# A two-layer attention and feed-forward kernel: values rounded to fp8 by clip and ratio, one-column scales moved from VectorE to GpSimd, and all engine orders written anew

## The chip, the cores and the metric

The kernel runs on the 8 cores of one Trainium2 chip, each with its own share of the batch and with no exchange between cores. The metric is the time of one execution in microseconds of device time, taken on the slowest core. TensorE is called PE here, VectorE DVE, ScalarE ACT, GpSimd POOL and SyncE SP, as in the profile.

## The reference, cut to what matters

The input is 32 sequences of 64 tokens with 256 features. Four blocks follow each other, each on the layer norm of the running sum and each added back to it: (a) cross attention with 32 heads in 8 groups, (b) a feed-forward block of hidden width 1024 with quantised activations, (c) a recurrence with decaying sums (WKV) against the context, (d) a feed-forward block of hidden width 1024 in fp8.

```
x = x + xattn(layernorm(x), ctx, mask, w_q, w_k, w_v, w_o, b_o)            # a
h = silu(bit_linear(x', w_gate)) * bit_linear(x', w_up)                    # b, x' = layernorm(x)
x = x + bit_linear(rms_norm(h, ln_weight), w_down)
x = x + wkv(w, u, k=layernorm(x), v=ctx)                                   # c
g = gelu(qdot(x', w_gating[0])) * qdot(x', w_gating[1])                    # d, x' = layernorm(x)
x = x + qdot(g, w_linear)                                                  # qdot casts both sides to fp8 e4m3
```

`bit_linear` rounds its activations to 127 steps of the row's largest absolute value and its weights to -1, 0, 1 times their mean absolute value. `rms_norm` needs the mean square of each row of h. In block d the product g is cast to fp8 before the last product.

## The kernel before

Each core has 256 tokens in two tiles of 128 (t = 0, 1), tokens on the partitions. Everything is written out once for each tile: a function in the code issues the instructions of one step of one tile on one engine, and at the end of each engine's section stands the list of calls, by hand, that is this engine's order. Engines wait for each other by semaphores that count up, so within an engine an instruction that waits holds all that is listed behind it. SP issues all weight loads at the start in one fixed sequence (L246 to L259). Nothing in the loads changes.

The steps that matter here, by their names:

- Weights. `w_add_columns`, `w_round` and `w_signs` (ACT) make the ternary weights of block b; `w_mean` (DVE) their scales. `w_clip` and `w_at_least_one` (DVE), `w_beyond` (ACT) and `w_join` (POOL, L321, 24 pieces of 256 columns) make the fp8-rounded weights of block d: near = w clipped to plus or minus 128 in fp8, ratio = max(|w|/128, 1) in fp8, and w8 = near times ratio in bf16. This is work that no tile waits for until block d, and it is strewn between the other steps.
- Block b. `a_sum` (L1055), `statistics`, `mean_and_variance`, `variance` and `root` (POOL, L287) give the layer norm; `b_scale`, `b_factor` and `b_integers` the rounded input. `b_scales` (L1086, L1087) makes the two dequantisation scales of gate and up, one column each, which `b_silu` (ACT) and later steps need. `b_gated` (L1112) writes h. `b_squares` (ACT) sums the squares of each half, `b_rms_scale` (L1099) and `b_mean_square` (L1093, L1096) turn them into the mean square, and `b_rms` on POOL takes its root (L330, `pow`) and one product (L331). `b_weigh` multiplies h by the norm's weight, one half on POOL (L326) and one on DVE (L1118); `b_largest` (L1122), `b_hidden_scale` (L1130), `b_hidden_inverse`, `b_hidden_factor` and `b_hidden_integers` (L1141) round the hidden values. PE turns them (`b_turn_hidden`), ACT copies them (`b_take_hidden`), PE multiplies (`b_down`) and `b_sum` (L1145) adds.
- Block c. `normalise` (L990), `c_turn` (PE), `c_key` (L1151), the exponentials on ACT, two scans for each tile (L1159, L1169), a reciprocal (L1181) and some products on DVE and POOL, `c_turn_back` (PE), `c_sum` (L1193).
- Block d. `normalise(t, "d")`, `d_turn` (PE), `d_take` (ACT, fp8), `d_up` (PE, L648), `d_gelu` (ACT, L894), `d_gated` (DVE, L1197, bf16). Then g is rounded to fp8's precision while it stays bf16, by four DVE steps: `d_powers` (L1206) keeps the exponent bits, `d_constants` (L1210) makes of them a large constant, `d_put_on` (L1213) adds it and `d_take_off` (L1216) takes it off again. Tile 0 goes in one piece of 1024 columns, tile 1 in two of 512. `d_down` (PE, L658), `d_out` (ACT, L898) and `d_sum` (L1219) end the tile, and SP stores it.
- Matmuls on zeros (`keep_clock`, L398, two for each call of `clock_...`) fill gaps of PE.

## Time and profile before

| what | value |
| --- | --- |
| median of 3 runs | 88.0 us (87.22 to 89.49) |
| the profiled execution's own time | 88.4 us |
| its span on the slowest core (core 1) | 86.9 us |
| spans of the other cores | 84.0 to 85.4 us |

The profile shows the slowest core. All times of instructions count from the start of its span; the 1.5 us between its span and its time lie around it. A line such as "L1130 ... bs<-bs 128x1" is a DVE, ACT, PE or POOL instruction of that line of the kernel, written tile first, with partitions x elements.

### The profile page before, as it was taken

Reading aid. Unit: us, or ns where it says so; the run is one execution under the profiler, and the core shown is the slowest. Engines: PE = TensorE matmul, PEld = TensorE weight load, DVE = VectorE, ACT = ScalarE, POOL = GpSimd, SP = SyncE. Lnnn points to the kernel's source line nnn. Section 1 sums busy time; section 2 is a strip of 40 time slices with the busy share of each in tenths; the row PEclk is TensorE's granted clock in tenths of the full one; section 3 lists DMA queues with packets and bytes.
Section 4 is the critical chain, followed back from the end, with each engine's and each line's share of the span. In section 5 each row is a group of like instructions: output and inputs, shape, how many; then the busy total and the mean of one; then the engine's idle time right before and its main releaser. Section 6 shows DMA issues by size and latency. Waiting matters only on the chain.

```text
span 86.9 us, 1620 instructions; the slowest of 8 cores (84.0 to 86.9 us)
## 1 busy us (share of the span) xinstructions
PE 62.3 (72%) x496; PEld 34.4 (40%) x496; DVE 67.2 (77%) x171; ACT 51.4 (59%) x88; POOL 43.0 (49%) x70
## 2 busy tenths in 40 slices
PE   1489958979549999996986969760319959693360
PEld 1046724544136585443432425240114328462220
DVE  0214046999489979997999799789999999999910
ACT  0520477974999999949989969565040048240110
POOL 6604000008200799993588759997306406995000
PEclk9999999999955555589999999999655899999855
DMA  0989999999999950000000000000000000000011
GB/s 2 225 133 242 279 279 347 313 332 393 290 310 366 317 202 25 0 0 0 8 4 0 0 0 0 0 0 0 0 0 4 0 0 8 0 0 0 0 60 60
DMA packets 2746, 9.12 MB, mean 105 GB/s; under 512 B 433, under 2 KB 1330, under 8 KB 1970
## 3 DMA queue, kind: packets, MB, share of 16 engines
q1 hardware_dynamic: 2304, 8.82, 33.0%
q10 hardware_dynamic: 434, 0.20, 0.8%
q8 instruction: 4, 0.07, 0.3%
q14 instruction: 4, 0.03, 0.1%
HBM read 8.75 MB, written 0.26 MB: 104 GB/s over the span
## 4 chain that ended last, share of the span: by engine, by line
DVE 29%; PE 21%; DMA 19%; issue 11%; ACT 6%; POOL 6%; SPq 4%; DVEq 0%; POOLq 0%
DMA raw<-in_w_up 19%; PE bank L398 5%; PE bank L564 4%; DVE soft L1197 3%; PE bank L548 3%; DVE late L1181 3%; POOL bs L330 3%; ACT tern L830 2%; PE bank L529 2%; PE bank L658 2%; DVE soft L1213 2%; POOL w L321 2%; DVE b_h L1112 2%; DVE late L1159 1%; ACT L894 1%
## 5 line engine op out<-in xcount | busy, mean ns | idle before, releaser
L398 PE MATMUL bank<-zeros 128*128 128x512 bf16 x76 | 24.1, 448 | 2.7 <-POOL half L270 1.8
L321 POOL TENSOR_TENSOR w<-w_near,w_ratio 128x256 bf16<-128x256 fp8e4 x24 | 16.8, 723 | 17.5 <-DVE w_ratio L1072 17.5
L398 PEld LDWEIGHTS bank<-zeros 128*128 128x128 bf16 x76 | 8.1, 112 | 11.3 <-issue 7.5
L830 ACT ACTIVATE tern<-raw 128x2048 bf16<-128x2048 f32 x3 | 5.7, 1915 | 1.8 <-DMA raw<-in_w_up 1.3
L1039 DVE TENSOR_TENSOR soft<-soft 128x512 f16<-128x512 f32 x8 | 5.6, 730 | 1.4 <-ACT soft L822 1.4
L841 ACT ACTIVATE tern<-raw 128x1024 bf16<-128x1024 f32 x6 | 6.2, 1056 | 0.0
L848 ACT ACTIVATE w_ratio<-raw 128x1024 fp8e4<-128x1024 f32 x6 | 6.2, 1048 | 0.0
L981 DVE BATCH_NORM_STATS2 a_st<-x_all 128x6 f32<-128x256 f32 x2 | 0.9, 427 | 6.1 <-DMA x_all<-in_x 6.1
L822 ACT ACTIVATE soft<-bank,pad_col 128x512 f32<-128x512 f32 x8 | 5.1, 689 | 0.0
L1025 DVE TENSOR_REDUCE nmx<-bank 128x8 f32<-128x512 f32 x8 | 5.0, 675 | 0.0
L658 PE MATMUL bank<-w,soft 128*128 128x256 bf16 x16 | 2.9, 341 | 3.0 <-POOL w L321 1.6
L1067 DVE TENSOR_SCALAR w_near<-raw 128x1024 fp8e4<-128x1024 f32 x6 | 4.5, 748 | 0.5 <-DMA raw<-in_w_gating 0.5
L595 PE MATMUL bank<-tern,b_qT 128*128 128x512 bf16 x16 | 3.9, 378 | 1.1 <-ACT b_qT L851 1.1
L315 POOL TENSOR_SCALAR raw<-raw,winv 128x512 f32<-128x512 f32 x4 | 4.6, 1157 | 0.0
L891 ACT ACTIVATE d_xT<-bank 128x256 fp8e4<-128x256 f32 x2 | 0.8, 384 | 6.4 <-PE bank L631 6.4
L548 PE MATMUL bank<-vbd,soft 128*128 128x18 bf16 x96 | 3.2, 176 | 1.8 <-DVE soft L1039 1.8
L548 PEld LDWEIGHTS bank<-vbd,soft 128*128 128x128 bf16 (+1 forms) x96 | 3.4, 108 | 2.6 <-issue 2.5
L898 ACT CAST d_o<-bank 128x256 bf16<-128x256 f32 x2 | 0.7, 372 | 6.2 <-PE bank L658 6.2
L837 ACT ACTIVATE raw<-raw,winv 128x1024 f32<-128x1024 f32 x4 | 4.4, 1159 | 0.0
L338 POOL TENSOR_TENSOR late<-late,ctxT 128x256 f32<-128x256 f32 x2 | 2.1, 1046 | 4.7 <-DVE late L1174 4.7
L648 PE MATMUL bank<-d_xT,w 128*128 128x128 fp8e4 x64 | 3.9, 219 | 0.7 <-POOL w L321 0.7
L617 PE MATMUL bank<-cf,b_c 128*128 128x128 f32 x4 | 1.1, 374 | 4.5 <-DVE b_c L990 4.5
(154 smaller groups left out, 159.9 us busy)
## 6 DMA issues: line engine op xcount, KB each, us to landing
raw<-in_w_gating SPq DMA_DIRECT2D x2, 1024.0 KB, 17.2
raw<-in_w_gate SPq DMA_DIRECT2D x1, 1024.0 KB, 13.9
raw<-in_w_up SPq DMA_DIRECT2D x1, 1024.0 KB, 16.3
raw<-in_w_down SPq DMA_DIRECT2D x1, 1024.0 KB, 19.6
raw<-in_w_linear SPq DMA_DIRECT2D x1, 1024.0 KB, 25.2
lnw<-in_ln_w SPq DMA_DIRECT2D x1, 512.0 KB, 25.8
...
```

The costliest lines, as they stand in the source:

```text
L315: G.tensor_scalar(w_rnd[:, 2, part], raw[:, 2, part], winv[:, 2:3], ROUND, ALU.mult, ALU.add)._wait_ge(E["w_inv"], 3).then_inc(E["w_rnd2"], 1)
L321: G.tensor_tensor(w8[:, w, part], w_near[:, w, part], w_ratio[:, w, part], ALU.mult)._wait_ge(E["w_top"], 2 * w + h // 4 + 1).then_inc(E[" ...
L398: mm(bank[at][:], zeros[:, 0:P], zeros[:], start=True, stop=True)
L548: last = mm(bank[3 + t][:, j * 18:(j + 1) * 18], part[:, t, c, here], vbd[:, t, v, g, :, :].rearrange("p b d -> p (b d)"), start=(part is ...
L658: last = mm(bank[3 + t][:, 0:D], d_y[:, t, c, :], wl8[:, c, :], start=(c == 0), stop=(c == HC - 1))
L822: A.activation(probs[:, t, c, :], score_bank(TILES * G4 + n)[:], ACT.Exp, bias=pad_col[:, t:t + 1], scale=SCALE)._wait_ge(E["a_st"], n + 1 ...
L830: A.activation(tern[:, w, :], raw[:, w, :], ACT.Abs, accum_out=asum[:, w:w + 1])._wait_ge(E[loaded], 16).then_inc(E["w_abs"], 1)
L841: A.activation(w_half(tern, w, h), w_half(w_rnd, w, h), ACT.Sign, bias=-ROUND)._wait_ge(E[("w_rnd", "w_rnd", "w_rnd2")[w]], (2 * w + h + 1 ...
L848: A.activation(w_ratio[:, w, part], raw8[:, w, part], ACT.Abs, scale=1.0 / E4_TOP, saturate=False).then_inc(E["w_far"], 1)
L1025: V.tensor_reduce(nmx[:, t, c * 8:(c + 1) * 8], score_bank(i)[:].rearrange("p (r m) -> p r m", m=S), X, ALU.max, negate=True)._wait_ge(E[" ...
L1039: V.tensor_tensor(p_low[:, t, c, :], probs[:, t, c, :], p_high[:, t, c, :], ALU.subtract)._wait_ge(E["a_exp"], t * G4 + c + 1).then_inc(E[ ...
L1067: V.tensor_scalar(w_near[:, w, part], raw8[:, w, part], -E4_TOP, E4_TOP, ALU.max, ALU.min, saturate=False).then_inc(E["w_clip"], 1)
```

## The change

Three things are changed.

1. Block d's rounding. The four DVE steps are replaced by the method that the weights already use: `d_clip` (DVE) writes g clipped to plus or minus 128 in fp8, `d_beyond` (ACT) writes |g|/128 in fp8, and `d_join` (DVE) computes max(ratio, 1) times near and writes bf16.
2. `b_scales`, `b_rms_scale` and `b_mean_square`, ten instructions on one column, are issued by POOL in place of DVE. Their formulas and semaphores stay.
3. The order of calls on PE, ACT, DVE and POOL is another one throughout.

```diff
-        d_buf = soft[:, TILES * HID:].bitcast(BF16).rearrange("p (k t c n) -> p k t c n", k=4, t=TILES, n=P)
-        d_g, d_a, d_p, d_m = (d_buf[:, k] for k in range(4))
-        d_t, d_y = d_p, d_a
+        d_buf = soft[:, TILES * HID:2 * TILES * HID].bitcast(BF16).rearrange("p (k t c n) -> p k t c n", k=2, t=TILES, n=P)
+        d_g, d_a = d_buf[:, 0], d_buf[:, 1]
+        d_y = d_a
+        d_eight = soft[:, 2 * TILES * HID:2 * TILES * HID + HID].bitcast(FP8).rearrange("p (k t c n) -> p k t c n", k=2, t=TILES, n=P)
+        d_near, d_ratio = d_eight[:, 0], d_eight[:, 1]
...
+            def b_scales(t):
+                pool.wait_ge(E["w_scale"], 2)
+                G.tensor_scalar(bs[:, t, 4:5], wsc[:, 0:1], bs[:, t, 1:2], 1.0 / Q_MAX, ALU.mult, ALU.mult)._wait_ge(E["b_dq"], t + 1)
+                G.tensor_scalar(bs[:, t, 5:6], wsc[:, 1:2], bs[:, t, 1:2], 1.0 / Q_MAX, ALU.mult, ALU.mult).then_inc(E["b_cu"], 1)
...
@@ ScalarE
+            def d_beyond(t, h):
+                act.wait_ge(E["d_a"], 2 * t + D_PARTS[t][h + 1] // 4)
+                part = slice(D_PARTS[t][h], D_PARTS[t][h + 1])
+                A.activation(d_ratio[:, t, part, :].rearrange("p c n -> p (c n)"), d_a[:, t, part, :].rearrange("p c n -> p (c n)"),
+                             ACT.Abs, scale=1.0 / E4_TOP, saturate=False).then_inc(E["d_far"], 1)
@@ VectorE
-            def d_powers(t, h):
-                V.tensor_scalar(part_of(d_p, t, h).bitcast(U16), part_of(d_a, t, h).bitcast(U16), 0x7F80, None,
-                                ALU.bitwise_and)._wait_ge(E["d_a"], 2 * t + D_PARTS[t][h + 1] // 4).then_inc(E["d_p"], 1)
-            def d_constants(t, h):
-                V.tensor_scalar(part_of(d_m, t, h), part_of(d_p, t, h), 2.0 ** -6, 24.0, ALU.max, ALU.mult)._wait_ge(E["d_p"], t + h + 1).then_inc(E["d_m"], 1)
-            def d_put_on(t, h):
-                V.tensor_tensor(part_of(d_t, t, h), part_of(d_a, t, h), part_of(d_m, t, h), ALU.add)._wait_ge(E["d_m"], t + h + 1).then_inc(E["d_t"], 1)
-            def d_take_off(t, h):
-                V.tensor_tensor(part_of(d_y, t, h), part_of(d_t, t, h), part_of(d_m, t, h), ALU.subtract)._wait_ge(E["d_t"], t + h + 1).then_inc(E["d_y"], 1)
+            def d_clip(t, h):
+                V.tensor_scalar(part_of(d_near, t, h), part_of(d_a, t, h), -E4_TOP, E4_TOP, ALU.max, ALU.min,
+                                saturate=False)._wait_ge(E["d_a"], 2 * t + D_PARTS[t][h + 1] // 4).then_inc(E["d_clip"], 1)
+            def d_join(t, h):
+                dve.wait_ge(E["d_clip"], t + h + 1)
+                V.scalar_tensor_tensor(out=part_of(d_y, t, h), in0=part_of(d_ratio, t, h), scalar=1.0, in1=part_of(d_near, t, h),
+                                       op0=ALU.max, op1=ALU.mult)._wait_ge(E["d_far"], t + h + 1).then_inc(E["d_y"], 1)
...
@@ the list of calls on VectorE, block d
+            normalise(1, "d", d_x)
+            w_clip(2, 1)
             d_gated(0, 0)
...
@@ the list of calls on GpSimd, block c
             root(0, "c")
...
             w_join(1, 6)
+            w_join(1, 7)
+            w_join(2, 0)
+            root(1, "c")
```

`b_rms_scale` and `b_mean_square` move as `b_scales` does. On ACT the new calls stand as `d_gelu(1, 0)`, `d_beyond(0, 0)`, `d_beyond(1, 0)`, `d_gelu(1, 1)`, `d_beyond(1, 1)`. On PE, `a_turn_heads(1)` and `a_output(1)` stand earlier, with one pair of filler matmuls ahead of `a_output(1)` in place of ten matmuls in a row; in block d, the filler between the two `d_up` is gone and three pairs stand behind the last `d_up` (`clock_out` twice, `clock_end(0)`), and one more between the two `d_down`. On ACT, `w_keep` is called in the attention block in place of behind `b_take_hidden(0, 1)`.

The end of DVE's program in the kernel before, from tile 1's layer norm of block d on (`a_x` is the normalised input, `w_ratio` weight rounding, `soft` holds g and its rounding):

```order
L1072 TENSOR_SCALAR w_ratio<-w_ratio 128x1024
L1197 TENSOR_TENSOR soft<-bank,soft 128x512
L990 TENSOR_SCALAR a_x<-x_all,d_mv,d_rs 128x256
L1197 TENSOR_TENSOR soft<-bank,soft 128x512
L1206 TENSOR_SCALAR soft<-soft 128x1024
L1210 TENSOR_SCALAR soft<-soft 128x1024
L1213 TENSOR_TENSOR soft<-soft 128x1024
L1216 TENSOR_TENSOR soft<-soft 128x1024
L1197 TENSOR_TENSOR soft<-bank,soft 128x512
L1206 TENSOR_SCALAR soft<-soft 128x512
L1197 TENSOR_TENSOR soft<-bank,soft 128x512
```

The same place now, up to the last step of the rounding:

```order
L1026 TENSOR_SCALAR a_x<-x_all,d_mv,d_rs 128x256
L1103 TENSOR_SCALAR w_near<-raw 128x1024
L1216 TENSOR_TENSOR soft<-bank,soft 128x512 x2
L1225 TENSOR_SCALAR soft<-soft 128x1024
L1216 TENSOR_TENSOR soft<-bank,soft 128x512
L1225 TENSOR_SCALAR soft<-soft 128x512
L1230 SCALAR_TENSOR_TENSOR soft<-soft 128x1024
L1216 TENSOR_TENSOR soft<-bank,soft 128x512
L1225 TENSOR_SCALAR soft<-soft 128x512
L1230 SCALAR_TENSOR_TENSOR soft<-soft 128x512 x2
```

Three roundings of four steps became three of two (L1225, L1230), tile 1's first gated half moved ahead of tile 0's join, and tile 1's layer norm with a weight clip moved ahead of the first gated half.

POOL's program from tile 1's root of block b (`b_rs`) to the root of tile 0's mean square (`bs<-bs,half`), before (`w` is a weight join, `b_hw` the weighing of h, `raw` a weight rounding):

```order
L287 TENSOR_TENSOR b_rs<-b_ve,half 128x1
L321 TENSOR_TENSOR w<-w_near,w_ratio 128x256
L326 TENSOR_TENSOR b_hw<-b_h,lnw 128x512
L315 TENSOR_SCALAR raw<-raw,winv 128x512
L326 TENSOR_TENSOR b_hw<-b_h,lnw 128x512
L330 TENSOR_TENSOR bs<-bs,half 128x1
```

And now:

```order
L289 TENSOR_TENSOR b_rs<-b_ve,half 128x1
L345 TENSOR_SCALAR bs<-bs 128x1
L341 TENSOR_SCALAR bs<-wsc,bs 128x1
L342 TENSOR_SCALAR bs<-wsc,bs 128x1
L308 TENSOR_SCALAR keep<-keep,wkeep 128x2x64 x2
L323 TENSOR_TENSOR w<-w_near,w_ratio 128x256
L317 TENSOR_SCALAR raw<-raw,winv 128x512
L328 TENSOR_TENSOR b_hw<-b_h,lnw 128x512
L351 TENSOR_SCALAR bs<-bs 128x1
L328 TENSOR_TENSOR b_hw<-b_h,lnw 128x512
L354 TENSOR_SCALAR bs<-bs 128x1
L332 TENSOR_TENSOR bs<-bs,half 128x1
```

Five one-column instructions stand in this stretch that were DVE's, and the two of `keeps` (L308), which stood in block c; the weight rounding went ahead of both weighings.

POOL's program in block c and d now, from tile 0's root of c to tile 1's root of d:

```order
L289 TENSOR_TENSOR c_rs<-c_ve,half 128x1
L323 TENSOR_TENSOR w<-w_near,w_ratio 128x256 x3
L289 TENSOR_TENSOR c_rs<-c_ve,half 128x1
L357 TENSOR_TENSOR late<-late,ctxT 128x256 x2
L289 TENSOR_TENSOR d_rs<-d_ve,half 128x1
L323 TENSOR_TENSOR w<-w_near,w_ratio 128x256 x3
L289 TENSOR_TENSOR d_rs<-d_ve,half 128x1
```

Before, the two of `keeps`, two joins and one product stood between the roots of c, and nothing between the roots of d; the eight joins of the last weight stood behind them.

## Rows read from the trace of the kernel before

**Rows 1.** Span and mean granted TensorE clock of the slowest core.

```profile
core 1: 86.9 us, clock 0.853
```

**Rows 2.** The page's part 1: busy time, share of span, instructions.

```profile
PE 62.3 (72%) x496; PEld 34.4 (40%) x496; DVE 67.2 (77%) x171; ACT 51.4 (59%) x88; POOL 43.0 (49%) x70
```

**Rows 3.** The chain that ended last: start us, us, what.

```profile
5.15 16.33 DMA raw<-in_w_up
...
82.03 1.88 PE bank L658 x8
...
84.34 0.42 DVE x_all L1219
```

**Rows 4.** Timeline of ACT: start, us, line, tiles, count, idle before.

```profile
32.15 3.23 ACT L837 ACTIVATE raw<-raw,winv 128x1024 f32<-128x1024 f32 x3
...
45.28 1.05 ACT L848 ACTIVATE w_ratio<-raw 128x1024 fp8e4<-128x1024 f32 x1
...
71.08 1.28 ACT L894 ACT_TABLE_LOAD   x1
72.38 0.60 ACT L894 ACTIVATE soft<-bank 128x512 bf16<-128x512 f32 x1
```

**Rows 5.** Timeline of PE: attention's output products, and tile 0's of block d.

```profile
31.39 2.05 PE L564 MATMUL bank<-tail,att 128*128 128x256 f32 x4
...
38.79 1.13 PE L564 MATMUL bank<-tail,att 128*128 128x256 f32 x4
...
71.64 1.95 PE L648 MATMUL bank<-d_xT,w 128*128 128x128 fp8e4 x32
```

**Rows 6.** The page's part 2: granted TensorE clock in 40 slices of 2.17 us, in tenths.

```profile
PEclk9999999999955555589999999999655899999855
```

**Rows 7.** Timeline of POOL in blocks b, c and d.

```profile
43.74 1.27 POOL L326 TENSOR_TENSOR b_hw<-b_h,lnw 128x512 f32<-128x512 f32 x1 [1.22 <-DVE b_h L1112]
44.99 1.13 POOL L315 TENSOR_SCALAR raw<-raw,winv 128x512 f32<-128x512 f32 x1
...
48.14 1.05 POOL L330 TENSOR_TENSOR bs<-bs,half 128x1 f32<-128x1 f32 x1 [0.63 <-DVE bs L1096]
...
51.23 1.32 POOL L330 TENSOR_TENSOR bs<-bs,half 128x1 f32<-128x1 f32 x1 [1.05 <-DVE bs L1096]
52.62 0.19 POOL L331 TENSOR_TENSOR bs<-bs 128x1 f32<-128x1 f32 x1
52.76 2.43 POOL L321 TENSOR_TENSOR w<-w_near,w_ratio 128x256 bf16<-128x256 fp8e4 x4
55.17 0.43 POOL L335 TENSOR_SCALAR bs<-bs,wsc 128x1 f32<-128x1 f32 x1
55.57 0.71 POOL L287 TENSOR_TENSOR c_rs<-c_ve,half 128x1 f32<-128x1 f32 x1
56.28 1.66 POOL L306 TENSOR_SCALAR keep<-keep,wkeep 128x128 f32<-128x128 f32 x2
```

**Rows 8.** Timeline of DVE in blocks b, c and d.

```profile
52.05 1.21 DVE L1122 TENSOR_REDUCE bs<-b_hw 128x1 f32<-128x1024 f32 x1
...
53.82 0.20 DVE L1130 TENSOR_SCALAR bs<-bs 128x1 f32<-128x1 f32 x1
...
58.19 0.48 DVE L1145 SCALAR_TENSOR_TENSOR x_all<-bank,bs,x_all 128x256 f32<-128x256 f32 x1 [0.38 <-PE bank L612]
...
69.83 0.32 DVE L990 TENSOR_SCALAR a_x<-x_all,d_mv,d_rs 128x256 f32<-128x256 f32 x1
...
70.40 0.69 DVE L1067 TENSOR_SCALAR w_near<-raw 128x1024 fp8e4<-128x1024 f32 x1
...
73.98 0.68 DVE L1197 TENSOR_TENSOR soft<-bank,soft 128x512 bf16<-128x512 f32 x1
...
80.40 0.49 DVE L1210 TENSOR_SCALAR soft<-soft 128x512 bf16<-128x512 bf16 x2
80.80 0.75 DVE L1213 TENSOR_TENSOR soft<-soft 128x512 bf16<-128x512 bf16 x2
```

304 lines of the change are left out of this document (146 added, 158 removed).

## The prediction

> **What bounds the kernel now.** I read the spans first: core 1 ends last, with 86.9 us of span [rows 1], so its trace is the one to work in. Its profiled execution took 88.4 us, 1.5 us more than the span; the median of the three runs shown is 88.0 us. The busy table comes next: DVE is the busiest engine with 67.2 us, ACT and POOL have room over the whole [rows 2]. But no engine bounds all of it, so I read the chain of waits from its start and split the span in five.
>
> Until 21.5 us the chain is one transfer, the up weights [rows 3]. Nothing in the change touches the loads. From there ACT works without a gap until tile 1's heads are turned, with the weight steps as its filler [rows 4]. From about 40 us the chain is nearly all DVE, apart from two short visits to POOL for the roots of the mean square. Block c (58 to 70 us) is DVE alone. Block d is DVE's gating and rounding, then a last product of 1.88 us, a copy and an add that ends at 84.34 + 0.42 = 84.76 [rows 3]. The output's store takes the other 2.1 us of the span.
>
> I use three marks of the trace: tile 1's `b_hidden_scale` at 53.82 (mark 1), tile 0's `normalise` of block d at 69.83 (mark 2), and the end at 84.76 [rows 3, 8].
>
> **Prices.** Both DVE steps on whole tiles that are new have near relatives. `d_clip` is a clip that writes fp8, as the weight clip of 1024 columns in 0.69 us, some 0.61 to the next start [rows 8]. I take 0.60 for 1024 columns and 0.35 for 512. `d_join` reads two tensors. The nearest rows are the reduction of 1024 columns in 1.21 and the gating of 512 in 0.68 [rows 8]; I take 1.15 and 0.65. Bounds: half of that, as the two-tensor steps on bf16 (0.75 for two of 512, [rows 8]), and 1.5 times, as the join of weights on POOL takes longer than any DVE row. `d_beyond` on ACT is the same function on the same number of columns as the weights' ratio, 1.05 for 1024 [rows 4]; 0.6 for 512, as the gelu of 512 [rows 4].
>
> Of the four steps they replace, two constants of 512 columns took 0.49 together and two additions of 512 took 0.75 [rows 8]. So these steps were already quick, and the clip is not quicker than either of the first two. The gain is that four steps become two. The Trainium skill (DVE: opcode table, instruction layouts, handler registers and perf-mode slots; section Perf-mode slots) says that a one-source step reaches four elements a cycle only if input and output are both 2 bytes wide, that one with an fp8 stream reaches two, and that a two-source step needs 16-bit operands for two. It speaks against this change: both new steps fall to a slower slot. The weight clip's 0.61 for 1024 columns agrees. By the rule and by the rows the sum is the same here, 1.15 for the join; if the join ran at the two-a-cycle rate, the end would come 0.8 us sooner.
>
> A one-column step on DVE costs 0.1 to 0.2 us of its time; ten go, so 1.5 us. On POOL I have for one column 0.19 (a product), 0.43 (a scale with two operands) and 1.05 to 1.32 (a root) [rows 7]. The moved steps are of the second kind, so 0.43 each; the ends 0.19 and 1.32 I keep for the range.
>
> **Up to mark 1.** Before, tile 1's output product ran at 38.79 in 1.13 us, behind ten filler matmuls; tile 0's took 2.05, since the clock was at half, 1.2 GHz, from 24 to 37 us [rows 5, 6]. Now two filler matmuls stand ahead of it. It waits for ACT's copy of the turned heads. ACT's exponentials end near 31.9; behind them stand now two ratios (0.95 to the next start), two copies, `w_keep` and two roundings (3.23 for three, [rows 4]): 1.9 + 0.6 + 0.2 + 2.1 gives 36.6. With 0.3 us of handover and 1.13 or 1.92 for the product it ends at 38.0 to 38.9; I take 38.4, against 39.94. That is 1.5 us won. But DVE now does tile 0's last norm steps, a weight maximum and two weight clips (0.6 each) before the first gated half, all behind `a_sum(1)`: 5.1 us in sum, so that half starts at 43.5, against 42.98. ACT's own list is as long as before up to `b_take(0)`: one ratio more (0.95) for one wait of 1.2 less.
>
> Then POOL decides. From 38.4: tile 1's variance 1.4 later, root 0.7: 40.5. Scale 0.43, wait to 41.0 for `b_scale(1)`, two scales 0.86: 41.9. Keeps 1.66, join 0.61, weight rounding 1.13: 45.3. Weighing 1.27, mean square 0.43, weighing 1.27, mean square 0.43: 48.7. Root 1.05: 49.7; before it ended at 49.19 [rows 7]. DVE would be there at 49.2, so it waits. Then product 0.19, two joins 1.2, four one-column steps 1.7: 52.9; root 1.05: 54.0. DVE's own path (scale and inverse 0.3, reduction 1.15, factor and scaled maximum 0.35, two roundings 0.9, two weight maxima 1.25) takes 3.95 from 49.75 and comes at 53.7. Mark 1 at 54.0, +0.2. So the time that DVE gives up here comes back as waits for POOL; what is left over are fillers already done: one clip and two maxima that stood behind mark 1 or beside it.
>
> **Mark 1 to mark 2.** Before: 16.0 us. Now rounding of tile 1, `b_sum(0)`, statistics: 2.75. Then POOL makes tile 0's root of block c (0.7), three joins (1.8; before, two joins and the two keeps), and tile 1's root (0.7). DVE has `c_key(0)` and then stands still at `normalise(1, "c")` until 5.95 us after the mark, at about 59.95. From `b_sum(1)` at 58.19 to mark 2 the trace has 11.64 us of DVE without a gap [rows 8]. Of these `b_sum(1)` and the statistics of tile 1, 1.0 us, now come before, and tile 1's quotient, 0.35, comes in: 11.0. So mark 2 is at 70.95, +1.1. The cover that is gone is the stretch in which POOL's joins ran behind DVE's work: without that stand of 1.1 us mark 2 would be at 69.8. The table of the exponentials is now loaded behind the last `b_take_hidden`, 1.28 us as at 71.08 [rows 4]; it ends before `c_key(0)` does and costs nothing.
>
> **Mark 2 to the end.** Let N be mark 2. Gelu of tile 0 starts at N + 2.55 as before, held by its table load [rows 4]. Tile 1's variance is ready at N + 1.7. POOL had three joins behind tile 0's root and is free at about that time; root 0.8, `normalise` 0.32: N + 2.9. Here DVE idles 0.8 us that it used before. Weight clip 0.6, two gated halves 1.3: N + 4.8. Clip of tile 0: 5.4. Gated 6.05, clip 6.4. ACT's `d_beyond(0, 0)` ran from 5.3 to 6.35, so the join starts at 6.4 and ends at 7.55. Gated 8.2, clip 8.55, joins 9.2 and 9.85. Before, the last product started at 82.03, N + 12.2, and all eight matmuls were left, at half clock: 1.88 us [rows 3, 6]. Now the first four run during the last join, and PE has had `d_down(0)` and filler until just before, so four are left at full clock: 0.55. Copy, add, handovers: 0.9. End at N + 11.35 against N + 14.93: 3.6 us won, 2.35 in DVE's list and 1.25 behind it, of which some 0.8 is the clock.
>
> Sum: 70.95 + 11.35 + 2.1 = 84.4 of span, and with 1.5 us around it 85.9 us. That is 2.5 us under the profiled execution and 2.1 us (2.4%) under the median.
>
> **Rivals.** (1) POOL becomes the bound and the kernel slower. Nine one-column steps stand on its list between tile 1's root of block b and mark 1, and each waits for the one before. The same root took 1.05 and 1.32 us [rows 7], depending on what DVE ran beside it. If every one-column step costs over 0.86, the nine add 3.9 us and the time passes 89.8; at 1.0 it is 91.0. For it: POOL's root takes that long on one column. Against: 0.43 and 0.19 on the very kind of step. The Trainium skill (GPSIMD Engine Reference, Key points) says that POOL shares its SBUF interfaces with VectorE and contends with steps that read two SBUF tensors; by it the weighing on DVE just beside would stretch them, which is this rival. No row shows it for a scale.
>
> (2) The clock is at half when tile 0's `d_up` runs. PE stands idle about 6 us between `c_turn(1)` and `c_turn_back(0)`, as before, but eight filler matmuls follow in place of twelve. The 32 matmuls took 1.95 [rows 5]; doubled, DVE gets its gated halves up to 1.5 us later: 87.4. For it: the clock came back at 68 us, near the end of the filler [rows 6]. Against: the filler ran at half rate, 3.4 us of work still.
>
> (3) My two stands at POOL don't come, as one-column steps take 0.2 and joins hide: mark 1 at 53.0, mark 2 at 69.2, time 84.2.
>
> (4) The end gives nothing: ACT, with three more steps among its gelus, holds the joins, for instance by table loads of 1.28 between absolute value and gelu. Three loads, partly hidden, give 88.3. Against: the weights' ratios ran between silu steps without a load.
>
> **How the numbers follow.** Forecast 0.58, own range 84.8 to 87.1; rival 1 0.10 at 91.0; rival 2 0.12 at 87.4; rival 3 0.15 at 84.2; rival 4 0.05 at 88.3. 2% is about what a measurement of this kernel can tell from no change, so the bounds are 86.2 and 89.8. Faster: rival 3 and 0.37 of the forecast's 0.58, 0.52. Slower: most of rival 1, 0.08. Same: 0.40. The range from 84.0 to 88.8 leaves out rival 1 and a little on the other side.
>
> **What would show it.** In the profile of the changed kernel: the last product of the kernel starts with four of its matmuls done and its last four take about 0.5 us at full clock; the join of 1024 columns near 1.15, `d_beyond` near 1.05; the granted clock in the last slices at 1.0; a wait of DVE for POOL's `c_rs` of about 1 us near 59 us, and one for `d_rs` of some 0.8; one-column steps of POOL near 0.4. Wrong would be: one-column steps over 0.8 on POOL, table loads between the last gelus, a late `a_output(1)` (after 39.5), or PE at half clock in `d_up`.

## The result

The changed kernel takes 90.08 us (median of 4 runs, 89.50 to 90.66) against 88.75 for the kernel before beside it (4 runs). The ratio is 1.029, 95% interval 1.015 to 1.043: slower, though the interval leaves open whether by more than 2%. The prediction had 85.9 us. Its profiled execution took 90.66 us; core 7 ends last with a span of 89.1 us.

The page of the kernel after, parts 1 and 2 (busy time, and the granted TensorE clock in 40 slices):

```profile
PE 63.6 (71%) x496; PEld 35.1 (39%) x496; DVE 67.3 (76%) x155; ACT 53.5 (60%) x91; POOL 46.5 (52%) x80
...
PEclk9999999999955555556999999579975555999999
```

The total of DVE hardly moved and ACT's grew by 2.1 us [rows 2], and the clock stays at its full level in the last slices, where it fell before [rows 6]. The chain's part of the page names the change that counts. For the kernel before:

```profile
DVE 29%; PE 21%; DMA 19%; issue 11%; ACT 6%; POOL 6%; SPq 4%; DVEq 0%; POOLq 0%
```

and for the kernel after:

```profile
POOL 25%; DMA 23%; issue 13%; DVE 13%; PE 13%; SPq 5%; ACT 3%; POOLq 0%; DVEq 0%
```

POOL went from 6% of the chain to 25%. In the chain of core 7, step by step, that is one stretch from 27 to 56.8 us: weight rounding, bias, joins, keeps, weighing, and the new one-column steps (L341 to L354) between them, up to DVE's hidden scale of tile 1 (L1149). Some of its lines:

```profile
29.27 0.69 POOL raw L317
29.96 1.12 POOL x_all L294
31.08 1.71 POOL raw L317 x2
...
44.14 2.08 POOL keep L308 x2
...
47.48 1.70 POOL b_hw L328
...
54.20 0.86 POOL bs L351
...
55.23 0.91 POOL bs L354
...
56.22 0.56 POOL bs L332
...
56.81 0.23 DVE bs L1149
```

The chain alone doesn't prove that POOL bound all of this stretch. It also runs through pieces called "issue" (1.53 us up to 38.59, 1.11 up to 42.02) in which POOL's own timeline has it waiting for DVE's variance:

```profile
38.60 0.61 POOL L289 TENSOR_TENSOR b_rs<-b_ve,half 128x1 f32<-128x1 f32 x1 [1.57 <-DVE b_ve L1023]
...
42.03 0.59 POOL L289 TENSOR_TENSOR b_rs<-b_ve,half 128x1 f32<-128x1 f32 x1 [1.14 <-DVE b_ve L1023]
```

To place the time I took these marks in every core's timeline: the landing of the up weights (start of ScalarE's sum over them), `a_sum(1)`, the first `b_gated`, `b_hidden_scale(1)` (mark 1), `normalise(0, "d")` (N, mark 2), and the end of the last add. The stages between them, medians over the 8 cores of one profiled execution, in us; the column "us" is the median of all runs. In some executions the cores of a die run at a lower clock and the time is longer; the ratios leave these out. The kernels ran on several chips, each beside the kernel before, so the ratios compare, the medians only roughly; for "none" no ratio is on record.

| kernel | to a_sum(1) | to b_gated | to mark 1 | to N | to the end | us | ratio (95%) |
|---|---|---|---|---|---|---|---|
| before | 17.95 | 3.01 | 10.84 | 16.01 | 14.39 | 88.75 | |
| after | 18.08 | 5.02 | 11.12 | 17.85 | 12.25 | 90.08 | 1.029 (1.015 to 1.043) |
| e1 | 18.34 | 3.02 | 10.84 | 16.01 | 13.31 | 87.89 | 0.984 (0.974 to 0.994) |
| e2 | 18.06 | 3.03 | 10.55 | 15.96 | 15.20 | 88.73 | 0.998 (0.991 to 1.004) |
| e7 | 17.98 | 3.13 | 10.56 | 15.96 | 14.11 | 87.34 | 0.995 (0.990 to 1.000) |
| e3 | 18.16 | 5.29 | 10.44 | 17.84 | 12.17 | 89.14 | 1.010 (1.001 to 1.020) |
| e4 | 18.18 | 5.02 | 11.12 | 17.85 | 13.15 | 90.17 | 1.024 (1.017 to 1.030) |
| e5 | 17.25 | 4.60 | 12.47 | 18.62 | 12.20 | 92.58 | 1.043 (1.029 to 1.057) |
| e9 | 18.37 | 4.78 | 11.12 | 17.89 | 12.17 | 89.86 | 1.022 (1.014 to 1.030) |
| e10 | 18.38 | 4.21 | 12.45 | 19.21 | 12.27 | 91.26 | 1.035 (1.022 to 1.048) |
| e13 | 18.88 | 5.02 | 11.12 | 17.86 | 12.26 | 91.34 | none |
| e14 | 17.78 | 4.24 | 12.46 | 18.52 | 12.16 | 90.64 | 1.022 (1.011 to 1.033) |
| e17 | 18.01 | 3.38 | 12.66 | 18.20 | 12.17 | 90.61 | 1.017 (1.006 to 1.028) |
| e8 | 18.62 | 5.80 | 10.94 | 17.84 | 12.17 | 91.72 | 1.033 (1.023 to 1.044) |
| e12 | 18.18 | 4.82 | 10.51 | 19.04 | 12.16 | 91.11 | 1.033 (1.019 to 1.046) |
| e6 | 17.39 | 5.02 | 11.12 | 19.56 | 15.61 | 95.77 | none |
| e15 | 28.10 | 3.99 | 11.27 | 16.27 | 14.29 | 99.93 | none |
| e11 | 17.94 | 3.02 | 10.84 | 16.01 | 14.55 | 89.06 | 1.011 (1.000 to 1.022) |
| e16 | 18.08 | 3.02 | 10.84 | 16.01 | 13.78 | 87.75 | 0.989 (0.980 to 0.998) |
| e18 | 18.12 | 3.01 | 10.84 | 16.02 | 13.45 | 86.56 | 0.973 (0.962 to 0.983) |

From `a_sum(1)` to N the change costs 4.1 us (29.9 to 34.0), and behind N it wins 2.1. About 1.1 of both is only a shift: `w_at_least_one(2, 1)` (0.69) and `c_quotient(1)` (0.42) now stand ahead of N. The windows of the three stages up to N tell VectorE's work and its waiting apart; first core 1 of the kernel before, then core 7 of the one after (window, its length, busy time and count by engine, clock):

```profile
39.96:42.98 3.02, 2.18 (x12) 0.91 (x10) 2.75 (x11) 2.99 (x5) 1.19 (x2) 1.00 0.02 5
42.98:53.82 10.84, 9.23 (x50) 4.11 (x50) 10.29 (x26) 9.75 (x18) 8.03 (x10) 1.00 0.00 1
53.82:69.83 16.01, 8.68 (x40) 3.97 (x38) 15.09 (x37) 5.26 (x12) 9.42 (x14) 0.79 0.00 1
```

```profile
40.67:45.69 5.02, 4.23 (x21) 1.71 (x20) 4.85 (x16) 4.54 (x6) 3.48 (x7) 0.89 0.02 5
45.69:56.81 11.12, 8.88 (x46) 4.13 (x44) 9.22 (x19) 9.13 (x18) 10.39 (x16) 0.94 0.00 0
56.81:74.66 17.85, 10.01 (x44) 4.38 (x42) 15.85 (x38) 4.57 (x10) 8.15 (x14) 0.69 0.00 0
```

The third column of busy times is DVE. Added up, its work there grew from 28.1 to 29.9 us, and its idle time from 1.7 to 4.1. In the second window POOL is busy 10.4 of 11.1 us, where it was 8.0 of 10.8.

### The profile page after: what moved, and what is told of

Its sections match the earlier page's. It is cut to its first block, busy times and chain, and to the rows that moved or that the text cites. A ratio compares the mean times of both kernels' runs of the same rounds, so it can differ in the third digit from the quotient of the medians.

```text
span 89.1 us, 1623 instructions; the slowest of 8 cores (85.8 to 89.1 us)
## 1 busy us (share of the span) xinstructions
PE 63.6 (71%) x496; PEld 35.1 (39%) x496; DVE 67.3 (76%) x155; ACT 53.5 (60%) x91; POOL 46.5 (52%) x80
## 4 chain that ended last, share of the span: by engine, by line
POOL 25%; DMA 23%; issue 13%; DVE 13%; PE 13%; SPq 5%; ACT 3%; POOLq 0%; DVEq 0%
DMA tail<-in_w_tail 23%; POOL w L323 5%; PE bank L425 4%; POOL b_hw L328 3%; POOL raw L317 3%; PE bank L675 3%; POOL x_all L294 3%; POOL keep L308 2%; DVE soft L1230 2%; DVE late L1200 2%; POOL bs L332 2%; PE bank L651 2%; DVE soft L1216 1%; POOL bs L354 1%; PE bank L685 1%
## 5 line engine op out<-in xcount | busy, mean ns | idle before, releaser
L425 PE MATMUL bank<-zeros 128*128 128x512 bf16 x76 | 24.8, 453 | 1.8 <-POOL half L272 1.8
L323 POOL TENSOR_TENSOR w<-w_near,w_ratio 128x256 bf16<-128x256 fp8e4 x24 | 18.0, 769 | 12.8 <-DVE w_ratio L1108 11.6
L1075 DVE TENSOR_TENSOR soft<-soft 128x512 f16<-128x512 f32 x8 | 6.5, 838 | 1.1 <-ACT soft L849 1.1
L918 ACT ACTIVATE d_xT<-bank 128x256 fp8e4<-128x256 f32 x2 | 0.8, 384 | 10.5 <-PE bank L658 10.4
L651 PE MATMUL bank<-cf,c_y 128*128 128x128 f32 x4 | 1.4, 449 | 6.6 <-DVE c_y L1208 6.6
L289 POOL TENSOR_TENSOR d_rs<-d_ve,half 128x1 f32<-128x1 f32 x2 | 1.2, 612 | 6.6 <-DVE d_ve L1023 6.6
L1108 DVE TENSOR_SCALAR w_ratio<-w_ratio 128x1024 fp8e4<-128x1024 fp8e4 x6 | 4.6, 768 | 0.0
L675 PEld LDWEIGHTS bank<-d_xT,w 128*128 128x128 bf16 x64 | 3.6, 98 | 1.9 <-issue 1.9
L317 POOL TENSOR_SCALAR raw<-raw,winv 128x512 f32<-128x512 f32 x4 | 4.1, 1038 | 0.3 <-DVE winv L1096 0.3
L894 ACT CAST b_hqT<-bank 128x512 bf16<-128x512 int16 x4 | 2.3, 586 | 3.2 <-PE bank L628 3.2
## 6 DMA issues: line engine op xcount, KB each, us to landing
raw<-in_w_up SPq DMA_DIRECT2D x1, 1024.0 KB, 16.5
```

The costliest lines, as they stand in the source:

```text
L317: G.tensor_scalar(w_rnd[:, 2, part], raw[:, 2, part], winv[:, 2:3], ROUND, ALU.mult, ALU.add)._wait_ge(E["w_inv"], 3).then_inc(E["w_rnd2"], 1)
L323: G.tensor_tensor(w8[:, w, part], w_near[:, w, part], w_ratio[:, w, part], ALU.mult)._wait_ge(E["w_top"], 2 * w + h // 4 + 1).then_inc(E[" ...
L425: mm(bank[at][:], zeros[:, 0:P], zeros[:], start=True, stop=True)
L675: last = mm(bk[:, h * P:(h + 1) * P], wg8[:, a, i, (4 * j + h) * P:(4 * j + h + 1) * P], d_xT[:, t, i, :], start=(i == 0), stop=(i == DC - 1))
L1075: V.tensor_tensor(p_low[:, t, c, :], probs[:, t, c, :], p_high[:, t, c, :], ALU.subtract)._wait_ge(E["a_exp"], t * G4 + c + 1).then_inc(E[ ...
```

## The experiments

The kernels e1 to e18 are those of the table.

### The parts, each with and without the others

e1 keeps every order of the kernel before and takes only the new rounding; e2 only the scales on GpSimd. e3 is the changed kernel with the scales back on VectorE, e4 the changed kernel with the old rounding. e7 has both parts in the old orders. The edit of e1, in VectorE's list (ScalarE gets its `d_beyond` behind the gelus as in the change):

```diff
-            d_powers(0, 0)
-            d_constants(0, 0)
-            d_put_on(0, 0)
-            d_take_off(0, 0)
+            d_clip(0, 0)
             d_gated(1, 0)
...
+            d_clip(1, 0)
+            d_join(0, 0)
```

> The kernel before with the new rounding of block d alone: clip, ratio and join in the change's order of these calls; everything else, the scales on VectorE too, in the order of before. Theory A (the change's orders cost some 4.8 us ahead of block d, the rounding wins 2.6 us in it): 2.0 to 2.8 us less than before, and from tile 0's layer norm of block d to the last add 12.2 to 12.6 us in place of 14.9 (slowest core of before) or 14.1 (core at full clock). Theory B (the rounding wins nothing of its own, what block d gained came from the filler matmuls and the joins moved ahead): within 1 us of before, that stretch 13.6 or more.

> The kernel before with the ten one-column steps of scales and mean square on GpSimd alone, put into its list near the place where VectorE had them; rounding and all other orders of before. Theory A (orders are the cost): within 0.7 us of before. Theory C (the one-column steps on GpSimd are the cost, since GpSimd's chain of weighing, mean square and root holds VectorE): 1.5 to 2.5 us more than before, with tile 1's hidden scale at 55.5 or later in place of 53.8.

> The changed kernel with the ten one-column steps back on VectorE, at the places in its list that they have in before relative to their neighbours. Theory A: 0.3 to 1.0 us less than the changed kernel, still above before (89 to 90). Theory C: 2 us or more less than the changed kernel (88 or less).

> The changed kernel with the old rounding of four VectorE steps in the places of clip and join, no ScalarE step for the ratio. Theory A: 1.5 to 2.8 us more than the changed kernel (91.5 to 93). Theory B: within 0.8 us of the changed kernel.

The edit of e7 beside that of e1, in GpSimd's list:

```diff
             w_join(0, 7)
+            b_scales(0)
             root(1, "b")
+            b_rms_scale(0)
...
             b_weigh(0)
+            b_mean_square(0, 0)
```

> The kernel before with both parts of the change, the new rounding and the one-column scales on GpSimd, in the orders of before (the new scales set among GpSimd's steps where their data come). Theory A: the two parts together are worth 1.1 to 1.4 us, 87.2 to 87.6 us against 88.7, all of the loss is in the orders. Theory C: the scales on GpSimd eat what the rounding wins, 88.7 or more.

The new rounding alone makes the kernel 1.6% faster, and the stage behind N is 1.1 us shorter (13.3). That is less than theory A said (2.0 to 2.8 us, a stage of 12.2 to 12.6) and more than theory B. Between e4 and the changed kernel the rounding is worth 0.9 us in that stage, but the whole time is the same (90.17 and 90.08 us): A's 91.5 to 93 was wrong, and what theory B forecast there came. The scales on GpSimd are worth nothing measurable: e2 has 0.3 us less up to mark 1 and gives it back at the end. The 0.8 of the medians there are 0.3 on like cores (14.39 for 14.11, 15.22 for 14.93), and the rest is that the last product ran at half clock on six of eight cores (1.86 us for 1.03), where in the kernel before it was three. In the new orders they cost time to mark 1, 11.12 against 10.44 in e3, less 0.27 in the stage before. With the orders of before all of the loss is gone (e1, e2, e7); with the new ones it is there whichever part is taken out (e4, and e3 too, though there it is small and only just clear of none). So the orders are the cause. e7 has a lower median than e1 but its ratio is nearer to one, with an interval that reaches 1.000; the two can't be told apart.

### What fills the two microseconds ahead of the first gated half

VectorE has 2.0 us of weight work there (one `w_at_least_one`, two `w_clip`) that it did elsewhere before. e5 puts it behind the gated halves:

```diff
-            w_at_least_one(1, 1)
...
-            w_clip(1, 1)
...
-            w_clip(2, 0)
             b_gated(0, 0)
             b_gated(0, 1)
+            w_clip(1, 1)
...
             b_hidden_scale(0)
+            w_at_least_one(1, 1)
+            w_clip(2, 0)
```

> The changed kernel with three weight instructions of VectorE put back behind the gated products: w_clip(1, 1) behind b_gated(0, 1), w_at_least_one(1, 1) and w_clip(2, 0) behind b_hidden_scale(0). Theory A (orders cost ahead of block d): the stretch from a_sum(1) to the first b_gated, 5.0 us in the changed kernel and 3.0 before, is 3.0 again, and most of the 2.0 stays won at the end: 88.3 us. Theory D (the weight work has to stand somewhere, and displaced it takes the place of idle time no more): the stretch is 3.0 but the next one, 11.1 to b_hidden_scale(1), grows to 12.5 to 13, and the time stays at 89.5 to 90. Theory C (the one-column steps on GpSimd are the cost) has no reason for any gain: 90.

The stage lost 0.4 us, not 2.0, and the two behind it grew by 1.35 and 0.8. Theory A's forecast missed. Theory D had the next stage right (12.47), but neither this one (3.0) nor the time, which at 92.6 us is above its 89.5 to 90. VectorE now stood still 0.98 us (core 7) for ScalarE's silu. The next path was tile 0's integers, which the new order has behind `a_sum(1)`. e9 puts them ahead and moves six filler matmuls of TensorE from behind `b_turn(0)` to ahead of it; e10 is e5 and e9 together:

```diff
             b_inverse_scale(0)
+            b_factor(0)
+            b_integers(0)
             a_sum(1)
-            b_factor(0)
...
+            clock_heads(1)
+            clock_heads(2)
+            clock_heads(3)
             b_turn(0)
```

> The changed kernel with b_factor(0) and b_integers(0) ahead of a_sum(1) on VectorE, as before, and the fillers clock_heads(1), (2), (3) of TensorE ahead of b_turn(0) in place of behind it. The stretch a_sum(1) to the first b_gated is 5.0 us in the changed kernel, 4.6 with the weight work alone put behind it, 3.0 before. Theory G (two paths of nearly one length end there: the weight work on VectorE, and tile 0's integers behind a_sum(1) with six fillers ahead of b_up(0, 0)): with this path alone shortened VectorE's weight work still holds the stretch at 4.9 to 5.1, the time at 90. Theory H (only the integers and the turn count): 3.3 us, 88.5.

> Both edits together: b_factor(0), b_integers(0) and the fillers as in the run with the integers of tile 0 first, and w_clip(1, 1), w_at_least_one(1, 1), w_clip(2, 0) behind the gated products. Theory G: only now does the stretch a_sum(1) to the first b_gated fall, to 3.0 to 3.5 us; the weight work then stands in the next stretches (12.5 and 18.6 us, as with it alone put behind), so about 89.5 in all. Theory H: no more than the integers alone bring.

4.78 for e9 and 4.21 for e10: each edit alone brings 0.2 to 0.4 us, as theory G has it (4.9 to 5.1 for e9), but both together don't bring the stage to its 3.0 to 3.5, so G was not the whole. ScalarE's timeline of the kernel after, core 7, shows a third path. Behind the copy of tile 1's heads stand 4.2 us of weight work ahead of `b_take(0)` (L878), where the kernel before had 2.0:

```profile
38.11 0.37 ACT L853 COPY att<-bank 128x256 f32<-128x256 f32 x1 [1.64 <-PE bank L583]
38.38 1.06 ACT L868 ACTIVATE tern<-raw 128x1024 bf16<-128x1024 f32 x1
39.33 1.14 ACT L864 ACTIVATE raw<-raw,winv 128x1024 f32<-128x1024 f32 x1
40.37 1.99 ACT L868 ACTIVATE tern<-raw 128x1024 bf16<-128x1024 f32 x2
42.59 0.37 ACT L878 CAST b_qT<-bank 128x256 bf16<-128x256 int16 x1 [0.23 <-PE bank L606]
```

In e10 this path is the one that ends last. On core 7 ScalarE runs from the copy of the heads to the silu without a wait, and VectorE, with its weight work gone, stands for it. ScalarE, then VectorE:

```profile
38.74 1.99 ACT L868 ACTIVATE tern<-raw 128x1024 bf16<-128x1024 f32 x2
40.63 0.35 ACT L878 CAST b_qT<-bank 128x256 bf16<-128x256 int16 x1
...
42.30 1.26 ACT L883 ACTIVATE soft<-bank,bs 128x512 f32<-128x512 f32 x2
```

```profile
43.02 1.29 DVE L1131 TENSOR_TENSOR b_h<-bank,soft 128x512 f32<-128x512 f32 x2 [1.23 <-ACT soft L883]
```

e13 moves two of these steps ahead of the copy, e14 does so on top of e10 and puts `w_beyond(1, 1)` behind `b_silu(1, 0)`:

```diff
+            w_signs(0, 1)
+            w_round(1, 1)
             a_take_heads(1)
-            w_signs(0, 1)
-            w_round(1, 1)
```

> The changed kernel with ScalarE's w_signs(0, 1) and w_round(1, 1) ahead of a_take_heads(1). In the changed kernel 4.2 us of weight work stand between a_take_heads(1) and b_take(0) on ScalarE, 2.0 in the kernel before. Theory K (three paths of nearly one length end at the first b_gated: VectorE's weight work, tile 0's integers, and ScalarE's weight work ahead of b_take(0)): with ScalarE's alone shortened, a_sum(1) to the first b_gated stays at 4.9 to 5.1 us, as VectorE's holds it; the time at 90. Rival L (ScalarE's weight work alone is the cause): that stretch 3.0 to 3.5 and the time 88.5.

> All three at once: the edit of the run with integers first and weights behind, ScalarE's w_signs(0, 1) and w_round(1, 1) ahead of a_take_heads(1), and its w_beyond(1, 1) behind b_silu(1, 0). Theory K: a_sum(1) to the first b_gated is 3.0 to 3.4 us at last (4.2 with the first two, 5.0 in the changed kernel), and from the landing of w_up to the first b_gated 21.0 to 21.6 us against 23.1. Rival M (the work is only carried along): 4.2 or more. For the whole time both expect 89 to 91, as VectorE's weight work now stands behind.

e13 alone changed nothing in the stage (5.02), as K says. e14 came to 4.24, against K's 3.0 to 3.4; that is what rival M forecast (4.2 or more), and no less than e10. Its TensorE timeline, core 7, shows why: eight filler matmuls, six of them put there by my own edit, run from 37.67, and the turn of tile 0's integers comes behind them:

```profile
37.67 1.89 PE L425 MATMUL bank<-zeros 128*128 128x512 bf16 x8
39.39 0.27 PE L606 MATMUL bank<-cb,b_q 128*128 128x128 bf16 x2
```

e17 spreads them:

```diff
+            clock_heads(1)
             a_output(1)
             clock_up(1)
-            clock_heads(1)
             clock_heads(2)
-            clock_heads(3)
             b_turn(0)
+            clock_heads(3)
```

> The run with three paths shortened, with TensorE's fillers spread: clock_heads(1) ahead of a_output(1), (2) ahead of b_turn(0), (3) behind it; there all three stood ahead of b_turn(0), 1.9 us of filler between a_output(1) and the turn, while tile 0's integers had been ready since before a_sum(1). Theory P (the fillers I had put there are the fourth path; without them the stretch is that of the kernel before): a_sum(1) to the first b_gated 3.1 to 3.5 us against 4.24, w_up to the first b_gated 21.0 to 21.4 against 22.0; the time 90. Rival: 4 or more, by TensorE's clock, which stays at its lower level longer with fewer fillers together.

3.38 us, in the range of theory P. Its rows: the turn follows four fillers, and VectorE waits 0.22 us.

```profile
38.04 1.03 PE L425 MATMUL bank<-zeros 128*128 128x512 bf16 x4
38.91 0.28 PE L606 MATMUL bank<-cb,b_q 128*128 128x128 bf16 x2
```

```profile
41.62 1.29 DVE L1131 TENSOR_TENSOR b_h<-bank,soft 128x512 f32<-128x512 f32 x2 [0.22 <-ACT soft L883]
```

So paths of nearly one length end at the first gated half: VectorE's weight work, the integers and ScalarE's weight work, and a fourth, the fillers, once they stand ahead of the turn. For ScalarE's the evidence is the rows of e10 above; no run shortens the other three and leaves it. But the whole is no better: from `a_sum(1)` to N e17 has 34.2 us, the changed kernel 34.0. The 1.6 us won come back as 1.5 to mark 1, where the three VectorE steps now stand.

e15 puts TensorE's and ScalarE's new orders up to the first silu into e1:

```diff
+            w_beyond(1, 0)
             a_take_heads(0)
+            w_keep()
             w_round(0, 1)
+            w_beyond(1, 1)
             w_round(1, 0)
```

> The kernel before with the new rounding, and only TensorE's and ScalarE's orders up to b_up(0, 1) and b_silu(0, 1) as in the change; VectorE, GpSimd and all behind as before. Theory K: ScalarE's weight work ahead of b_take(0) and TensorE's fillers alone make the stretch a_sum(1) to the first b_gated 4.0 to 4.6 us in place of 3.0, and the time 1 to 1.5 us more than the rounding alone: 89. Theory N (VectorE's order is the cause, the others only follow it): 3.0 to 3.3, 88.

The stage is 3.99, as K expected (4.0 to 4.6), but the time, 99.9 us, was foreseen by neither: the stage before it takes 28.1 us in place of 18.3. On core 0 TensorE stood up to 2.77 us for VectorE's weight scales and 2.58 for its heads, ScalarE 3.62 us and 3.16 for TensorE, and VectorE 2.56 for TensorE: the four lists only work as a set. It says little about the changed kernel.

### The stages on either side

e8 takes `w_clip(1, 0)` and `w_at_least_one(1, 0)` out from ahead of tile 1's heads. In the kernel after they took 1.13 and 1.22 us on core 7, where the same forms take 0.69 and 0.68 elsewhere:

```profile
34.28 1.13 DVE L1103 TENSOR_SCALAR w_near<-raw 128x1024 fp8e4<-128x1024 f32 x1
35.33 1.22 DVE L1108 TENSOR_SCALAR w_ratio<-w_ratio 128x1024 fp8e4<-128x1024 fp8e4 x1
```

```diff
-            w_clip(1, 0)
-            w_at_least_one(1, 0)
             a_inverse_sums(1)
...
             b_largest_of_x(0)
+            w_clip(1, 0)
+            w_at_least_one(1, 0)
```

> The changed kernel with w_clip(1, 0) and w_at_least_one(1, 0) taken out from ahead of a_inverse_sums(1) and put behind b_largest_of_x(0). Theory A: the stage from the landing of w_up to a_sum(1), 16.9 us on some cores and 19.0 on others, is 16.5 to 17.0 on most, as the stretched fillers (1.13 and 1.22 us) are off the path to a_normalise_heads(1); 1 us less in all unless the same work then stands ahead of b_integers(0): 89 us. Rival F (the two-fold first stage comes of PE's clock alone): it stays two-fold and the time at 90.

The first stage got no shorter (18.6), and 0.8 us were added behind it. F's forecast missed, since the stage was no longer two-fold (18.3 to 19.3 on all cores). Theory A's missed too, but the run doesn't test its reason: the edit moves the two steps within the stage, and they still stand ahead of `a_sum(1)`. Tile 1's output product now started 15.5 to 16.5 us into the stage on every core (15.3 to 17.2 in the kernel after). On core 0 it ended at 37.65, and VectorE came to `a_sum(1)` only at 38.85, behind the two steps, one of them stretched again:

```profile
36.88 0.69 DVE L1103 TENSOR_SCALAR w_near<-raw 128x1024 fp8e4<-128x1024 f32 x1
37.48 1.13 DVE L1108 TENSOR_SCALAR w_ratio<-w_ratio 128x1024 fp8e4<-128x1024 fp8e4 x1
...
38.85 0.42 DVE L1091 TENSOR_TENSOR x_all<-x_all,bank 128x256 f32<-128x256 f32 x1
```

e12 lightens GpSimd's list ahead of mark 1:

```diff
-            keeps()
-            w_join(1, 0)
-            w_round_down(3)
             b_weigh(0)
+            w_round_down(3)
...
             b_rms(1)
+            w_join(1, 0)
+            w_join(1, 1)
+            w_join(1, 2)
...
             root(0, "c")
+            keeps()
```

> The changed kernel with GpSimd's keeps() behind root(0, c), w_round_down(3) behind b_weigh(0), and w_join(1, 0), (1, 1), (1, 2) behind b_rms(1). In the changed kernel GpSimd is busy 10.4 us of the 11.1 from the first b_gated to b_hidden_scale(1), and VectorE idles 1.9 there, 1.8 of it before steps of GpSimd. Theory J (in this stretch GpSimd is the bound, by its weight work and the eight one-column steps together): the stretch is 9.9 to 10.3 us and VectorE idles under 0.8; 89.2 us, or all of it if nothing grows behind. Theory A without J: unchanged, 90.

Mark 1 came 0.6 us nearer (10.51; expected 9.9 to 10.3) and 0.2 were won ahead of it, so GpSimd does bind there; but the next stage grew by 1.2. VectorE now waits for tile 1's root of block c behind the work that was put off:

```profile
62.35 0.41 DVE L1026 TENSOR_SCALAR b_c<-x_all,c_mv,c_rs 128x256 f32<-128x256 f32 x1 [1.74 <-POOL c_rs L289]
```

In the kernel after that wait was 0.31 us. e6 gives VectorE's blocks c and d the old order, with the other engines' new:

```diff
             normalise(0, "c", c_x)
-            statistics(1, "c", "b_x2")
             c_key(0)
+            b_sum(1)
             c_bound_now(0)
```

> The changed kernel with VectorE's order behind b_hidden_scale(1), blocks c and d up to the second gated half of tile 0, as it was before. Theory A: b_hidden_scale(1) to the end, 30.1 us in the changed kernel, is 29.3 as in the kernel before with the new rounding alone, so 89.2 us. Theory E (c_quotient(1) and c_value_sums(1) are only on the other side of the mark normalise(0, d), and blocks c and d together cost nothing): the mark moves by 1.8 us and the time stays at 90.

95.8 us, which neither theory has. Both stages grew, by 1.7 and 3.4 us; the granted clock over the last one was 0.65 on the slowest core (0.95 in the kernel after). Like e15 it is a mismatch, not a measure of block c.

### The end

e11, e16 and e18 start from e1 and bring parts of block d's new order. In e1 GpSimd's eight joins of the last weights begin only behind tile 1's root and run 6.48 us, and the first d-clip beside them takes 1.01. e11 moves four joins ahead of the root, and VectorE's last two weight steps behind `normalise(1, "d")`:

```diff
             root(0, "d")
+            w_join(2, 0)
...
+            w_join(2, 3)
             root(1, "d")
...
+            normalise(1, "d", d_x)
+            w_clip(2, 1)
             d_gated(0, 0)
-            normalise(1, "d", d_x)
             d_gated(0, 1)
+            w_at_least_one(2, 1)
```

> The kernel before with the new rounding (scales on VectorE), and only the end in a new order: GpSimd's w_join(2, 0) to (2, 3) between root(0, d) and root(1, d), where it idles 3.5 us; VectorE's normalise(1, d) ahead of w_clip(2, 1) and d_gated(0, 0), and w_at_least_one(2, 1) behind d_gated(0, 1). Theory A (the gain is block d's, its order included, and nothing of the new order ahead of it is needed): normalise(0, d) to the end 12.3 us against 13.3 to 13.7 of the rounding alone, the first clip 0.70 in place of 1.01 and d_up(1, 0) no more behind a wait; 86.8 us against 87.9. Rival I (block d's new order lives on work done earlier by the new orders of blocks b and c): the end stays at 13.3 or more.

Slower than e1, and on rival I's side of the forecast, but by my own placing: the last four joins wait 2.93 us for `w_at_least_one(2, 1)`, take 3.98 beside VectorE's clips, and the last product waits for them. GpSimd, then TensorE, core 0:

```profile
74.16 3.98 POOL L323 TENSOR_TENSOR w<-w_near,w_ratio 128x256 bf16<-128x256 fp8e4 x4 [2.93 <-DVE w_ratio L1083]
```

```profile
78.39 2.88 PE L660 MATMUL bank<-w,soft 128*128 128x256 bf16 x16 [2.74 <-POOL w L323]
```

e16 moves the four joins alone, e18 also `w_clip(2, 1)`:

```diff
             c_quotient(1)
-            w_clip(2, 1)
             c_sum(1)
...
             normalise(1, "d", d_x)
+            w_clip(2, 1)
```

> The kernel before with the new rounding, and of block d's new order only GpSimd's: w_join(2, 0) to (2, 3) between root(0, d) and root(1, d). With the rounding alone GpSimd's eight joins run from N + 3.4 to N + 9.9 us (N: normalise(0, d)) and d_down(0) starts at N + 10.2 behind them. Theory O (behind the new rounding the end of the old order is held by GpSimd's joins, and the change's order wins by bringing them forward): d_down(0) starts at N + 9.3 to 9.7, N to the end is 12.6 to 12.9 us against 13.3 to 13.7; 87.3 us. Rival: the joins stretch the one-column steps and c_quotient(1) beside them, normalise(1, d) comes later and the end stays at 13.3 or more.

> The run of the old orders with the new rounding and GpSimd's four joins earlier, with w_clip(2, 1) behind normalise(1, d) on VectorE. There c_quotient(1) took 0.86 in place of 0.42 us and w_clip(2, 1) 1.12 in place of 0.69, both beside the joins, and normalise(1, d) stood at N + 4.54 against N + 3.78. Theory Q (the end is set by tile 1's way through normalise(1, d), which the joins stretch): normalise(1, d) at N + 3.4, N to the end 12.7 to 13.1 us against 13.8; 87.1 us. Rival: GpSimd's last joins wait for the later clip and d_down(0) with them: 13.6 or more.

e16 fell to its rival: the end is at N + 13.78. The joins brought forward run beside tile 1's quotient and the clip; core 1 of e16:

```profile
69.31 0.86 DVE L1200 TENSOR_TENSOR c_y<-late 128x256 f32<-128x256 f32 x1
70.09 1.12 DVE L1078 TENSOR_SCALAR w_near<-raw 128x1024 fp8e4<-128x1024 f32 x1
```

They took 0.42 and 0.69 in e1, and `normalise(1, "d")` came at N + 4.54 instead of 3.78. With the clip out of the way (e18) it came at N + 4.12, and the end at 13.45, better than e16 but short of Q's 12.7 to 13.1. The quotient still took 0.86, and `c_sum(1)` waited 0.53 for TensorE. The last product waited for `d_join`, not for the joins of weights, so the rival fell too. e18 is the fastest kernel measured here, 2.7% under the one before and well under the changed one; against e1 it isn't told apart, as the intervals overlap and its profiled end is no earlier.

## Why the prediction was wrong

The failed step is the term "1.5 us won" up to `a_sum(1)`. It had ScalarE's list as the path, where VectorE's list and a product at half clock ended last, and by the medians nothing was won (18.08 us for 17.95). Two smaller terms were mis-sized too, +1.1 between the marks (1.8) and the 3.6 us won at the end (2.1 to 2.6). Against core 7, all stages but the second took longer than forecast: 19.02 for 16.9; 5.02 for 5.1; 11.12 for 10.5; 17.85 for 16.95; 12.37 for 11.35. The differences add to 4.6 us, of which 2.1 are the first.

- **`a_sum(1)` at 38.4.** The terms given for ScalarE's list add to 36.7, not 36.6, which changes nothing. 16.9 us is what cores 5 and 6 took (16.89); four cores took 18.3 to 19.1, and the slowest decides. Its own sign of failure, a late `a_output(1)`, stands in the profile: on core 7 it ended at 40.6. ScalarE was not the path there: it stood 1.64 us for the heads, which came late by VectorE's list. Core 7, then core 6:

```profile
29.50 2.13 DVE L1075 TENSOR_TENSOR soft<-soft 128x512 f16<-128x512 f32 x2 [0.33 <-ACT soft L849]
...
35.33 1.22 DVE L1108 TENSOR_SCALAR w_ratio<-w_ratio 128x1024 fp8e4<-128x1024 fp8e4 x1
...
38.72 1.91 PE L591 MATMUL bank<-tail,att 128*128 128x256 f32 x4
```

```profile
28.27 1.29 DVE L1075 TENSOR_TENSOR soft<-soft 128x512 f16<-128x512 f32 x2
...
33.26 0.67 DVE L1108 TENSOR_SCALAR w_ratio<-w_ratio 128x1024 fp8e4<-128x1024 fp8e4 x1
...
35.99 1.06 PE L591 MATMUL bank<-tail,att 128*128 128x256 f32 x4
```

  L1075 is a pair of `a_low`, L1108 `w_at_least_one(1, 0)`, L591 tile 1's output product. The three differences, 0.84, 0.55 and 0.85 us, are the 2.1 us between the two cores, within 0.1. The two steps of VectorE are long on cores 0, 1, 4 and 7, the product on 1, 2, 4 and 7. The stage took 16.9 to 17.3 us on the cores with neither, 17.9 and 18.3 on those with one, 19.0 to 19.1 with both. In the kernel before the product took 1.13 us on all eight; the prediction named 1.92 as its other end and counted only part of it. This is read from one execution, and no run changes one of the three alone. What makes them differ from core to core with the same lists stays open.
- **5.1 us to the first gated half.** Right in size (5.02), and taken for VectorE's own list. It is a draw between several lists (e5, e9, e10, e14, e17), and the line that ScalarE's list was as long as before was wrong: 4.2 us against 2.0 behind the heads.
- **GpSimd decides mark 1.** Right (VectorE waits 0.80 us for it there, and e12 and e3 shorten the stage by taking work off it), and so is the claim that what VectorE gives up comes back as waits: 0.57, 0.46 and 0.80 us ahead of L1141 and the two L1149, and no gain in e2. The prices were off both ways: most one-column scales took 0.26 to 0.27 for my 0.43, but the last two 0.85 and 0.90, a weighing 1.70 for 1.27.
- **Block c.** The stand of 1.1 us at tile 1's normalising came elsewhere, and for another engine: VectorE waited 1.19 us ahead of `b_sum(1)` for TensorE's product (0.38 before), and only 0.31 for GpSimd's `c_rs`. VectorE's idle time in the stage rose by 1.1 us in all and its work by 0.8, 0.9 more than forecast.
- **The end, 3.6 us won.** Core to core it is 14.93 to 12.37, so 2.6; by medians 2.1, of which 0.9 to 1.1 is the rounding (e1, e4), and about 1.1 is work done earlier, which is no gain. The first clip took 1.17 for 0.60, the large join 1.22 for 1.15, the idle at `d_rs` 0.66 for 0.8. The last matmuls ran as forecast, started during the last join and at full clock.

The rows on VectorE and TensorE for the last point, core 7 of the kernel after:

```profile
77.41 0.41 DVE L1026 TENSOR_SCALAR a_x<-x_all,d_mv,d_rs 128x256 f32<-128x256 f32 x1 [0.66 <-POOL d_rs L289]
...
79.78 1.17 DVE L1225 TENSOR_SCALAR soft<-soft 128x1024 fp8e4<-128x1024 bf16 x1
...
81.95 1.22 DVE L1230 SCALAR_TENSOR_TENSOR soft<-soft 128x1024 bf16<-128x1024 fp8e4 x1
```

```profile
84.97 1.20 PE L685 MATMUL bank<-w,soft 128*128 128x256 bf16 x8 [0.20 <-DVE soft L1230]
```

Of the rivals, the first had the right side and a time that was met (89.8 to 91.0 us), but not by its mechanism, so that is luck in part. GpSimd decides mark 1, and of its 12.7 us in the chain from 44.1 on, weights and keeps have 3.3, the two weighings 3.0 and all one-column steps, the roots among them, 4.2. Of the moved ones only two came near 0.86 (0.85 and 0.90), where the rival needed all nine over it, and taking them off (e3) shortens the stage by 0.7. The second rival came true on cores 3 and 6 alone: tile 0's `d_up` took 3.43 and 3.38 us there for 1.95, and the end 13.9 and 13.8 us against 12.2. The third and the fourth didn't come; no table load stands between the last gelus.
